# An eight-core transformer layer: another chain for the rope frequencies and tables, a first norm scaled on ScalarE, and the queries' weight product moved behind the first attention

### What is the reference?

```python
def attn_a(x, w_q, w_k, w_v, w_o):            # 16 heads of 64
    q, k, v = x @ w_q.T, x @ w_k.T, x @ w_v.T
    q, k = rope(q, cos, sin), rope(k, cos, sin)   # theta = pos * 10000 ** (2 i / 64)
    return softmax(q @ k.T / 8) @ v @ w_o.T
def ffn(x):                                    # one 1024 x 1024 matrix, built from G1, G2
    return x @ unfold(G1, G2) + bias
def attn_b(x, Wqkv, bqkv, Wproj, bproj, gamma):   # one head of 1024, decay mask in blocks of 128
    q, k, v = split(x @ Wqkv + bqkv)
    return softmax(q @ k.T / 32 * mask) @ v @ Wproj + bproj
x = x + attn_a(layernorm(x), ...)      # x: 16 x 2048 x 1024, float32
x = x + ffn(layernorm(x))
x = x + attn_b(layernorm(x), ...)
x = x + ffn(layernorm(x))
```

### What does the change do?

The frequency chain drops the separate squaring of the step (five products in place of nine, 21 linked operations each in place of 25). The polynomials of the tables use one fused operation per coefficient. VectorE makes the first norm's statistics alone; ScalarE computes the scaled tile. The first 12 statistics come ahead of the tables, the last 4 are put between table operations. Input tiles get 7 buffers in place of 3. The values' weight product stays in the first stage, is kept on chip and stored by one DMA; the queries' product comes behind the first attention. The join ahead of the attention goes, six rope units (`NPRE`) stand ahead of it in place of eight, and the attention's fills take the other two. GpSimd builds the feed-forward matrix behind the sixth rope unit, and loads head group 2's weights behind that matrix.

```diff
 # SyncE
-                    if i >= 3:
-                        sy.wait_ge(sem["nma"], 48 * q + i - 2)
+                    if i >= 7:
+                        sy.wait_ge(sem["nma"], 48 * q + i - 6)
...
-                    for j in range(16):
-                        sy.wait_ge(sem["pcv"], 2 * (j + 1))
-                        dst = (wvpscr, mqkscr)[j // 8]
-                        sy.dma_start(out=dst[:, j % 8, :], in_=bv(O_P + (j % 2) * 2048, 1024)).then_inc(sem[f"pcs{j % 2}"], 16)
+                    sy.wait_ge(sem["pcv"], 16)
+                    sy.dma_start(out=wvpscr[:, :, :], in_=bv(O_QK + 16384, 8192)).then_inc(sem["wvps"], 16)
                     sy.wait_ge(sem["bbv"], 1)
                     sy.dma_start(out=bbscr[0:1, :], in_=bprow[:, :]).then_inc(sem["bbs"], 16)
-                for j in range(8):
-                    shuffle(0, j)
-                fence()
+                for j in range(NPRE):
+                    shuffle(j)
...
 # GpSimd
             for w in (1, 2, 4, 8, 16):
-                tw_mul(tw[0:1, w:2 * w], tw[0:1, 32 + w:32 + 2 * w], tw[0:1, 0:w], tw[0:1, 32:32 + w], P_hi, P_lo)
-                if w != 16:
-                    tw_mul(tw[0:1, 234:235], tw[0:1, 235:236], P_hi, P_lo, P_hi, P_lo)
-                    link(g_.tensor_copy(out=P_hi, in_=tw[0:1, 234:235]))
-                    link(g_.tensor_copy(out=P_lo, in_=tw[0:1, 235:236]))
+                tw_mul(w)
...
-                    g_.wait_ge(sem["nma"], 11)
-                    load_mat(O_QK, wv_b, "pw0")
-                    load_mat(O_QK + 16384, wp_b, "pw0")
-                    load_mat(O_YQ, wq_b, "pw1")
-                    load_mat(O_YQ + 16384, wk_b, "pw1")
+                    load_mat(O_YQ, wv_b, "pw0")
+                    load_mat(O_YQ + 16384, wp_b, "pw0")
...
-                fence()
-
-                load_group(2)
-                if q == 0:
+                if q == 0:
+                    g_.wait_ge(sem["qm"], NPRE)
+                    g_.wait_ge(sem["nma"], 16)
+                    g_.wait_ge(sem["bb"], 1)
...
+                g_.wait_ge(sem["qm"], 32 * q + 8)
+                load_group(2)
                 g_.wait_ge(sem["qm"], 32 * q + 16)
-                g_.wait_ge(sem["vf"], 32 * q + 16)
                 load_group(3)
                 g_.wait_ge(sem["qm"], 32 * q + 32)
                 g_.wait_ge(sem["vf"], 32 * q + 32)
                 load_mat(O_WO, wo_in, "wo")
+                if q == 0:
+                    load_mat(O_XT, wq_b, "pw1")
+                    load_mat(O_XT + 16384, wk_b, "pw1")
...
 # TensorE, in the attention's fill
-                            if j == 0:
-                                t.wait_ge(sem[f"wg{g % 2}"], 16 * n.up(f"wg{g % 2}"))
...
                         if k == 16:
+                            if it % 8 == 0:
+                                t.wait_ge(sem[f"wg{(it // 8 + 1) % 2}"], 16 * n.up(f"wg{(it // 8 + 1) % 2}"))
...
 # TensorE, behind the attention's join
+                if q == 0:
+
+                    t.wait_ge(sem["pw1"], 128)
+                    for u in range(16):
+                        if u >= 4:
+                            t.wait_ge(sem["pcv"], 16 + u - 3)
+                        weight_product(O_XT, O_XT + 16384, u, u % 4).then_inc(sem["pcm"], 1)
...
 # VectorE
+            def first_stats(q, i):
+                v.wait_ge(sem[f"xl{i % 7}"], 16 * n.up(f"xl{i % 7}"))
+
+                if i >= 2:
+                    v.wait_ge(sem["nma"], 48 * q + i - 1)
+                stats(fv(XSLOT1[i % 7], 1024), 0, i % 2, True)
+                n.up("rsa")
...
+                    if k in (18, 14, 10, 6):
+                        first_stats(0, 12 + (18 - k) // 4)
...
-                for k in range(8, -1, -1):
-                    link(v.tensor_tensor(out=sing, in0=sing, in1=aux, op=ALU.mult))
-                    link(v.tensor_scalar_add(out=sing, in0=sing, scalar1=CS[k]))
+                for k in range(9, 0, -1):
+                    link(v.scalar_tensor_tensor(out=sing, in0=sing, scalar=CS[k], in1=aux, op0=ALU.add, op1=ALU.mult))
...
 # ScalarE
+                        c.activation(out=nmr[:, slot:slot + 1], in_=nmean[:, slot:slot + 1], func=AF.Copy,
+                                     scale=rstd[:, 2 * slot + 1:2 * slot + 2]).then_inc(sem["nmr"], 1)
+                        c.wait_ge(sem["nmr"], n.up("nmr"))
+                        if i >= 2:
+                            c.wait_ge(sem["tpa"], 48 * q + i - 1)
+                        c.activation(out=bv(O_XH + slot * 2048, 1024), in_=fv(XSLOT1[i % 7], 1024), func=AF.Identity,
+                                     scale=rstd[:, 2 * slot + 1:2 * slot + 2], bias=nmr[:, slot:slot + 1]).then_inc(sem["nma"], 1)
```

More of the change, by code:

```diff
@@ L18 @@
 NT = 16
+NPRE = 6
 EPS = 1e-5
@@ L57 @@
 O_R = 208896
+XSLOT1 = [O_XR, O_XR + 4096, O_XR + 8192] + [O_QK + 16384 + i * 4096 for i in range(4)]
 XSLOT = [O_XR, O_XR + 4096, O_XR + 8192, O_R3 + 65536]
@@ L73, in at @@
         return self.n.get(name, 0)
[L76 removed]
+SEMS = ("init", "bias", "xl0", "xl1", "xl2", "xl3", "xl4", "xl5", "xl6", "bn", "ag", "nmr", "sta", "stb", "lg", "rsa", "rsb", "nma", "nmb",
         "tpa", "tpb", "tea", "teb", "tabi", "tv", "pv", "freq", "tabg", "tabl", "wg0", "wg1", "pw0", "pw1", "pcm", "pcv",
[1 row of a table removed]
+        "wvps", "mqs", "bb", "bbv", "bbs", "colm", "colv", "rep", "bprow", "vf", "va", "vd", "qm", "rpm", "ro",
         "sh0", "sh1", "sm", "ex", "av", "rc", "hv", "hf", "yn", "yt", "mld0", "mld1", "mm", "mo", "ms", "vones", "wo", "wm", "wq", "wvp",
@@ L129, in build_nc @@
         mv = sb("mv", [128, 8])
+        nmean = sb("nmean", [128, 2])
+        nmr = sb("nmr", [128, 2])
         rstd = sb("rstd", [128, 8])
@@ L163, in build_nc @@
         twt = fv(O_P + 8192, 512)
-        bprow = fv(O_P + 4096, 1024, 0, 1)
-        bkrep = bv(O_P + 10240, 1024)
+        bprow = fv(O_R4 + 28672, 1024, 0, 1)
+        bkrep = bv(O_XH + 2048, 1024)
         bvrep = bv(O_R, 1024)
@@ L181, in fence, with shuffle @@
                     sy.wait_ge(sem[k], stage[0])
-            def shuffle(g, j):
+            def shuffle(j):
                 r = n.up("ro")
                 par = (r - 1) % 2
-                which, s = (1 if j < 4 else 0), j % 4
+                g, which, s = j // 8, (1 if j % 8 < 4 else 0), j % 4
                 sy.wait_ge(sem["ro"], r)
@@ L212, in sp_program @@
                                              in_=src[blk * 32:blk * 32 + 32, :]).then_inc(sem["tabl"], 16)
-                    for j in range(16):
-                        sy.wait_ge(sem["pcv"], 2 * (j + 1))
-                        dst = (wvpscr, mqkscr)[j // 8]
-                        sy.dma_start(out=dst[:, j % 8, :], in_=bv(O_P + (j % 2) * 2048, 1024)).then_inc(sem[f"pcs{j % 2}"], 16)
+                    sy.wait_ge(sem["pcv"], 16)
+                    sy.dma_start(out=wvpscr[:, :, :], in_=bv(O_QK + 16384, 8192)).then_inc(sem["wvps"], 16)
                     sy.wait_ge(sem["bbv"], 1)
                     sy.dma_start(out=bbscr[0:1, :], in_=bprow[:, :]).then_inc(sem["bbs"], 16)
-                for j in range(8):
-                    shuffle(0, j)
-                fence()
-                for it in range(24):
-                    shuffle(it // 8 + 1, it % 8)
+                for j in range(NPRE):
+                    shuffle(j)
+                if q == 0:
+                    sy.wait_ge(sem["wvps"], 16)
+                for j in range(NPRE, 32):
+                    shuffle(j)
                 for par in range(2):
@@ L239, in sp_program @@
                 sy.dma_start(out=bv(O_WVP, 8192), in_=wvpscr[:, :, :]).then_inc(sem["wvp"], 16)
-                sy.dma_start(out=bv(O_MQK, 8192), in_=mqkscr[:, :, :]).then_inc(sem["wq"], 16)
+                if q:
+                    sy.wait_ge(sem["mqs"], 16)
+                    sy.dma_start(out=bv(O_MQK, 8192), in_=mqkscr[:, :, :]).then_inc(sem["wq"], 16)
                 sy.dma_start(out=fv(XSLOT[3], 1024), in_=x_in[q, 384:512, :]).then_inc(sem["xl3"], 16)
+                if q == 0:
+                    sy.wait_ge(sem["pcv"], 32)
+                    sy.dma_start(out=mqkscr[:, :, :], in_=bv(O_MQK, 8192)).then_inc(sem["mqs"], 16)
                 for i in range(NT):
@@ L289, in link, with tw_mul @@
                 g_.wait_ge(sem["pv"], n.up("pv"))
[L291 to L297, removed]
+            def tw_mul(w):
+                ah, al = tw[0:1, 1:w + 1], tw[0:1, 41:41 + w]
+                sh, sl = tw[0:1, w:w + 1], tw[0:1, 40 + w:41 + w]
+                t1 = tw[0:1, 80:80 + w]; t2 = tw[0:1, 96:96 + w]
+                u1 = tw[0:1, 112:112 + w]; u2 = tw[0:1, 128:128 + w]
+                e1 = tw[0:1, 144:144 + w]
                 link(g_.tensor_scalar_mul(out=u1, in0=ah, scalar1=4097.0))
@@ L301, in tw_mul @@
                 link(g_.tensor_tensor(out=t2, in0=ah, in1=t1, op=ALU.subtract))
[L302 to L305, removed]
+                sc1, sc2 = t1[:, w - 1:w], t2[:, w - 1:w]
```

(168 more changed lines are left out.)

8 lines of the change are left out of this document (3 added, 5 removed), and 1 row of the table SEMS.

### Where does the old version spend its time?

One profiled execution on the slowest core, in us unless ns is written; L12 is line 12 of the kernel. 1 busy time (PEld: TensorE's weight loads), 2 busy tenths in 40 slices (PEclk: granted clock), 3 DMA queues, 4 the chain that ended last, 5 costly groups with the idle time before them and its releaser, 6 DMA issues.

```text
span 2679.2 us, 46837 instructions; the slowest of 8 cores (2666.5 to 2679.2 us)
## 1 busy us (share of the span) xinstructions
PE 2328.7 (87%) x16344; PEld 1103.7 (41%) x16344; DVE 1262.4 (47%) x1698; ACT 1378.2 (51%) x1691; POOL 448.1 (17%) x540
## 2 busy tenths in 40 slices
PE   3029899999986999899993699999988799999997
PEld 3014344444432444344442344444433344444443
DVE  5442567666544545123333656666644544312333
ACT  3002599999995333321222289999999333322221
POOL 6400388000000333011110000000000133201111
PEclk9569899999998999999996899999999899999999
DMA  5461443200402211101116220100040212111111
GB/s 150 68 125 60 115 132 121 45 15 16 91 25 71 79 63 64 56 17 63 63 50 155 64 44 18 41 18 17 17 108 1 99 67 79 48 40 40 56 48 71
DMA packets 63905, 168.74 MB, mean 63 GB/s; under 512 B 13762, under 2 KB 30146, under 8 KB 61892
## 3 DMA queue, kind: packets, MB, share of 16 engines
q1 hardware_dynamic: 53188, 121.70, 13.7%
q0 software_dynamic: 10496, 44.05, 8.2%
HBM read 132.14 MB, written 39.85 MB: 64 GB/s over the span
## 4 chain that ended last, share of the span: by engine, by line
PE 79%; DVE 8%; issue 3%; SPq 3%; POOL 2%; DMA 2%; ACT 1%; DVEq 0%; POOLq 0%; ACTq 0%
PE ps L440 39%; PE ps L546 30%; PE ps L534 8%; SPq L193 2%; DMA arena<-x 2%; PE ps L444 1%; DVE bnst L762 1%; SPq L211 1%; DVE arena L793 1%; POOL arena L310 1%; ACT arena L1043 0%; DVE arena L773 0%; DVE arena L878 0%; DVE arena L877 0%; DVE arena L876 0%
## 5 line engine op out<-in xcount | busy, mean ns | idle before, releaser
L440 PE MATMUL ps<-arena 128*128 128x512 bf16 (+1 forms) x5456 | 1213.2, 380 | 157.7 <-DMA arena<-wp_b 61.1
L1043 ACT ACTIVATE arena<-ps 128x1024 bf16<-128x1024 f32 x1024 | 1005.6, 1026 | 179.9 <-PE ps L534 166.2
L546 PE MATMUL ps<-arena 64*128 64x512 bf16 (+1 forms) x7168 | 897.3, 360 | 21.9 <-DVE arena L878 14.4
L440 PEld LDWEIGHTS ps<-arena 128*128 128x128 bf16 x5456 | 499.3, 99 | 722.7 <-issue 202.9
L546 PEld LDWEIGHTS ps<-arena 64*128 64x128 bf16 x7168 | 366.5, 94 | 474.6 <-issue 377.3
L534 PE MATMUL ps<-arena 64*128 64x512 bf16 x2048 | 414.6, 386 | 43.0 <-DMA arena<-arena 19.1
L883 DVE RECIPROCAL arena<-arena 128x512 f32<-128x512 f32 x64 | 214.6, 3353 | 7.0 <-DVE arena L878 0.5
L992 ACT ACTIVATE rstd<-mv,cpool 128x1 f32<-128x1 f32 x128 | 37.5, 293 | 340.7 <-DVE mv L766 340.7
L762 DVE BATCH_NORM_STATS2 bnst<-arena 128x6 f32<-128x512 f32 x256 | 164.6, 685 | 73.9 <-DMA arena<-x 63.2
L534 PEld LDWEIGHTS ps<-arena 64*128 64x128 bf16 x2048 | 121.6, 95 | 160.7 <-issue 118.3
L444 PE MATMUL ps<-identb,arena 128*128 128x128 bf16 x1024 | 84.6, 230 | 116.8 <-DVE arena L773 115.5
(11 more groups left out here) (114 smaller groups left out, 1266.5 us busy)
## 6 DMA issues: line engine op xcount, KB each, us to landing
arena<-x SPq DMA_DIRECT2D x64, 512.0 KB, 3.4
arena<-arena SPq DMA_DIRECT2D x512, 32.0 KB, 1.9
xscr<-arena SPq DMA_DIRECT2D x32, 512.0 KB, 2.7
arena<-xscr SPq DMA_DIRECT2D x32, 512.0 KB, 3.3
out<-arena SPq DMA_DIRECT2D x32, 512.0 KB, 2.7
arena<-wqkv_a POOLq DMA_DIRECT2D x8, 1536.0 KB, 15.0
arena<-aexp POOLq DMA_DIRECT2D x32, 256.0 KB, 3.2
arena<-bexp POOLq DMA_DIRECT2D x32, 256.0 KB, 3.6
```

What stands on the lines that cost most here:

```text
L440: return t.matmul(out, lhsT, rhs, start=(c == 0), stop=(c == last), skip_group_check=True)
L546: i = t.matmul(banks[w], l_[hf * 64:hf * 64 + 64, :], r_[hf * 64:hf * 64 + 64, :], start=start, stop=stop, tile_position=(hf * 64, 0), ski ...
L1043: c.activation(out=bv(O_P + (k % 6) * 2048, 1024), in_=ps[:, b * 512:(b + 2) * 512], func=AF.Exp, scale=0.125).then_inc(sem["ex"], 1)
```

### How long did it take before?

| What | Value |
|---|---|
| Median of 3 runs | 2723.59 us |
| Range of the 3 runs | 2678.35 to 2952.87 us |
| The profiled execution | 2680.71 us |
| Its span on the slowest core | 2679.2 us (cores 2666.5 to 2679.2) |
| TensorE busy | 2328.7 us, 87% |
| ScalarE busy | 1378.2 us, 51% |
| VectorE busy | 1262.4 us, 47% |
| GpSimd busy | 448.1 us, 17% |
| DMA moved | 168.74 MB, mean 63 GB/s |

### Faster or slower?

Change in run time: -2.7%.

| | Before | Changed |
|---|---|---|
| Median of the runs taken | 2711.3 us (4 runs; 2682.6 and 2682.7 in the two later sets) | 2612.81 us (4 runs) |
| Ratio | 1 | 0.9727 (95% interval 0.9661 to 0.9792) |
| Span of the profiled execution, slowest core | 2679.2 us | 2610.9 us |

Against the 2682.7 us of the later sets the gain is 2.6%. The two profiled spans differ by 68.3 us. Both are read on the slowest core, and the cores of the changed kernel lie between 2588.1 and 2610.9 us, so a difference of one or two us between two places means nothing.

The account below looks back on a forecast made before the run. The prediction took the first sequence's opening as one serial chain until the first score at 290 us. It summed -104 + 33 + 35 - 12 = -48 us from 2680.7 and predicted 2635 us, range 2585 to 2685.

Parts of the forecast that it names:

- the wait for head group 2's weights: First attention: TensorE wants the weights near 340 us, they land near 372 behind GpSimd's matrix; about 35 us lost.
- the opening: First sequence's start to first score: attention starts near 186 us instead of 290, 104 us earlier.
- the second sequence: Second sequence: saves three units of shuffles and a join, about 12 us.
- the moved product: Queries' half of the weight products, now alone behind the first attention: costs 33 us with what surrounds it.
- The chain's end: GpSimd's frequency chain in the opening: 105 linked operations instead of 233, ending near 55 us.
- the twelve statistics: First sequence's norm: ScalarE sets the pace at some 3.5 us a tile, putting twelve statistics near 60 us.
- the tables: VectorE's rope tables in the opening: shorter but holding four statistics, still about 68 us, until 128 us.
- The step that the values' product hides: Opening: values' weight product hides under the tables' 32 copies, which end near 150 us.
- The way to the other side: Whole kernel near 2740 us if opening gains only 60 us, wait and queries' product cost 60 each; over 2% slower: 0.06.

### Why was the prediction right in its mechanism and too small in its size?

The forecast was 2635 us in a range of 2585 to 2685, and a change of -48 us by its sum; it was 2612.8 us and -68. The likeliest class, with a chance of 0.54, was named as within 2%; the kernel became 2.7% faster, which had 0.40. The terms were the right ones, and one of those that take time back, the wait for head group 2's weights, was sized far too large. That the sum came as near as 20 us is partly luck, since the misses point both ways: the opening came out 10 us better than forecast and the wait 21, the second sequence 9 us worse and the moved product 3.

**The main cause.** The opening of the first sequence is 113.8 us shorter: the first score starts at 176.0 us instead of 289.8. Two things make nearly all of it. No weight product stands between the rope tables' copies and the first rope any more: that stretch is 22 us instead of 82. And the tables begin at 54.6 us instead of 101.4. With the values' product held back until the copies had landed, the changed kernel took 2651.2 us, 38 more; with the old frequency chain put back, three runs took 2655.3 to 2655.9 us, 43 more. Together that is 81 us; less the 13.6 us of the wait for weights told below, it is about the 68 us that the change gained. The queries' product, the other half of what stood in those 82 us, is no gain by itself, since its time came back behind the attention.

**The opening, forecast at -104.** Right, and 10 us too small. The chain's end near 55 us and the twelve statistics near 60 came out at 47.2 and 53.9, the tables at 66.4 us against 68; the 10 us are these few us, added up along one serial path, with 3 more from first rope to first score. The step that the values' product hides carried most. It hid in another place than forecast, mainly under the tables and not under their copies: its 16 evictions start between 97.4 and 123.3 us, and the copies at 121.0. Held until the copies had landed, it stood in front of the first rope, with a bias row and two rope units 40.5 us of TensorE.

**What each part is worth alone was not forecast, and differs much from its place in the sum.** The shorter chain alone brought the kernel before only 19 us of an earlier first score and a time of 2658.2 us: the weights then load on top of the input tiles, and the norm on VectorE, with three tile buffers, waits for its tiles until 82 us. In the changed kernel, with seven buffers, the norm on ScalarE and half the weights to load there, the tables begin at 54.6; no run tells these three apart. The queries' product moved alone changed nothing (ratio 1.0004): 31 us sooner in the opening, 34 later behind the attention. Issuing the product's stores ahead of the tables' copies alone brought 20 us, a time of 2662.4 us, since the stores on the chain then took 9 and 14 us beside the weights' loads.

The kernel before shows the rule behind SyncE's part of it: its first store left at 190.9 us, right behind the last of 32 copies, though the two evictions that fill it fall between 120 and 140. The Trainium skill's page "DMA: Bandwidth & Descriptors", section "Anatomy of one DMA — SWDGE (gpsimd) path", says that a wait is served on the issuing sequencer and not by the DMA engines; the trace agrees, and the same holds for GpSimd's load behind the matrix below. Its section "Queues, rings and completion order" says that a DMA engine takes turns between the queues that have work; the 9.25 and 14.37 us of a store beside the weights' loads, against 2.65 us behind them, are in line with that, without singling it out.

**The queries' product behind the attention, forecast at +33.** Right: 41.0 us instead of 5.0 from the join to the first output, +36.0.

**The wait for head group 2's weights, forecast at +35.** The mechanism was right, and this is the term that was mis-sized. TensorE did wait in the ninth attention step for a load queued behind GpSimd's matrix, but 12.4 us, and the attention is 13.6 us longer. The forecast had the matrix run for 185 us (173 to 358) and the load for 14, which from 340 to 372 leaves 32 of its 35. The matrix took 166 us from its first load to its last store (163.6 to 329.7), and the weights landed 11.7 us later. In the kernel before the matrix's own 180 us (290.5 to 470.5) hold a wait of 13.8 us, as its first load landed beside the weight load issued just ahead of it; that load now stands behind. With the load put ahead of the matrix again, the matrix's first load was waited for again, 14.2 us, while TensorE's wait went: the kernel took 2599.2 us, 13.6 us less, with an attention of 560.5 us, as before.

**The second sequence, forecast at -12.** Wrong in size: -3.2. Three fewer units of shuffles did shorten the way from the first rope to the first score, from 38.2 to 31.3 us. But the norm in front of it became longer, 62.4 us from the first tile's arrival to the first rope instead of 58.7: ScalarE now does all of it at about 3.4 us a tile. In the first sequence the same move may have paid because VectorE was free for the tables; in the second it has no tables to make. That reading rests on the two traces and is not shown: no run took the norm back to VectorE.

**The way to the other side** (an opening that gains only 60 us, with the wait and the product at 60 each) did not come: they were 114, 14 and 36.

### What carries over to other kernels?

Lay out the serial path of an opening by the places where one engine hands over to the next, and ask of each piece whether it needs to stand there at all: of the 60 us, about half came from a product that had no reason to be behind the copies, not from making it faster. The other half came from a product that was moved to a later place where nothing hides it, and that is a swap: alone it changed the time by nothing. When something is moved forward on an in-order queue, look for the load that now stands behind it; here one load's place was worth 13.6 us.

### What did the hardware show that was not expected?

ScalarE's scaling of a 128x1024 tile from the on-chip buffer in float32 took 1.24 us, its copy of a transposed tile of the same size from the accumulators 1.00 us; the forecast had taken 1.02 us for both. The groups of ScalarE in the second sequence's opening (1380 to 1446 us) of the changed kernel, with columns as on the page:

```profile
L1041 ACT ACTIVATE arena<-arena,nmr,rstd 128x1024 bf16<-128x1024 f32 x15 | 18.6, 1239 | 2.2
L1020 ACT ACTIVATE arena<-ps 128x1024 bf16<-128x1024 bf16 x16 | 16.1, 1004 | 0.1
...
L1036 ACT ACTIVATE nmr<-nmean,rstd 128x1 f32<-128x1 f32 x15 | 4.4, 294 | 1.4
```

Even the 128x1 multiplication that makes the bias costs 0.29 us a tile. What takes 0.24 us more in the first, the type, the source or the per-partition scale and bias, was not taken apart.
